# A masked dynamic depthwise convolution with GDN on one core: a new order of work on every engine, finer fetches, and a fourth quarter in halves

**Trace summary.** How to read it: one execution, slowest core, us unless ns; L and a number is a source line. 1 busy time by engine, 2 the same in 40 slices (tenths; PEclk the granted TensorE clock), 3 DMA queues, 4 the chain that set the end, 5 groups by cost and what they waited for, 6 DMA issues and landing times.

```text
span 254.6 us, 2942 instructions
## 1 busy us (share of the span) xinstructions
PE 172.9 (68%) x980; PEld 63.9 (25%) x980; DVE 185.1 (73%) x220; ACT 153.9 (60%) x164; POOL 166.8 (66%) x92
## 2 busy tenths in 40 slices
PE   0014130077786997979779979986799987979580
PEld 0011130032323432313224313231443232332120
DVE  6743129988887499899755997999459999995031
ACT  2220555846856397999734979989147657463440
POOL 2000002243868589999693997999919999999920
PEclk9999999999797999999779998999589999999886
DMA  7999999999958999799998998574805565855775
GB/s 201 240 243 234 238 243 241 243 238 241 245 161 218 314 274 341 171 344 295 335 296 244 294 294 249 153 225 115 249 6 161 171 206 139 250 149 174 216 227 187
DMA packets 17828, 57.69 MB, mean 227 GB/s; under 512 B 3859, under 2 KB 3862, under 8 KB 17814
## 3 DMA queue, kind: packets, MB, share of 16 engines
q1 hardware_dynamic: 15360, 50.93, 71.4%
q10 hardware_dynamic: 2454, 6.59, 9.9%
HBM read 26.05 MB, written 25.17 MB: 201 GB/s over the span
## 4 chain that ended last, share of the span: by engine, by line
POOL 27%; PE 25%; DVE 15%; DMA 12%; SPq 6%; issue 6%; ACT 6%; ACTq 1%; POOLq 0%
POOL work L468 19%; PE acc L398 11%; PE den L415 9%; DVE acc L430 9%; POOL work L462 8%; DMA ximg<-in_x 7%; DVE y L430 5%; DMA out_y<-work 3%; SPq L246 3%; SPq L244 3%; ACT work L350 3%; PE acc L396 2%; PE den L355 2%; DMA sqd<-work 1%; ACT pool_out L291 1%
## 5 line engine op out<-in xcount | busy, mean ns | idle before, releaser
L430 DVE SCALAR_TENSOR_TENSOR acc<-ximg,taps,acc 128x1016 f32<-128x1016 f32 x81 | 103.5, 1278 | 33.2 <-PE acc L398 21.5
L468 POOL TENSOR_TENSOR work<-y,work 128x1024 f32<-128x1024 f32 x45 | 105.7, 2367 | 25.4 <-ACT work L350 25.1
L415 PE MATMUL den<-work,gam_e 96*32 96x512 f32 x576 | 92.1, 624 | 12.8 <-issue 4.8
L462 POOL TENSOR_TENSOR work<-y 128x1024 f32<-128x1024 f32 x32 | 60.1, 1893 | 50.4 <-DVE y L449 48.3
L416 PE MATMUL den<-sqd,gam_e 96*32 96x512 f32 x192 | 91.8, 624 | 0.0
L350 ACT ACTIVATE work<-den,beta_e 128x1024 f32<-128x1024 f32 x48 | 53.0, 1107 | 28.9 <-PE den L416 28.7
L398 PE MATMUL acc<-ximg,diag 128*128 128x512 f32 (+1 forms) x120 | 64.3, 663 | 0.0
L430 DVE SCALAR_TENSOR_TENSOR y<-ximg,taps,acc 128x1016 f32<-128x1016 f32 x48 | 61.1, 1273 | 1.7
L291 ACT ACTIVATE pool_out<-ximg 128x1920 bf16<-128x1920 f32 (+2 forms) x22 | 40.8, 1856 | 20.1 <-DMA ximg<-in_x 19.4
L326 ACT ACTIVATE acc<-ximg,par_s,taps 128x1024 f32<-128x1024 f32 x33 | 39.6, 1203 | 17.0 <-DVE y L449 16.7
L415 PEld LDWEIGHTS den<-work,gam_e 96*32 96x32 f32 x576 | 24.3, 113 | 74.3 <-issue 65.1
(11 more groups left out here) (47 smaller groups left out, 44.8 us busy)
## 6 DMA issues: line engine op xcount, KB each, us to landing
out_y<-work SPq DMA_DIRECT2D x48, 384.0 KB, 3.0
ximg<-in_x SPq DMA_DIRECT2D x32, 384.0 KB, 8.8
sqd<-work ACTq DMA_DIRECT2D x48, 128.0 KB, 3.3
out_y<-work SPq DMA_DIRECT2D x48, 128.0 KB, 3.6
ximg<-in_x SPq DMA_DIRECT2D x12, 432.0 KB, 9.6
ximg<-in_x SPq DMA_DIRECT2D x36, 128.0 KB, 9.3
ximg<-in_x SPq DMA_DIRECT2D x12, 144.0 KB, 9.9
ximg<-in_x SPq DMA_DIRECT2D x4, 336.0 KB, 6.0
```

The source lines that it names most:

```text
L415: nc.tensor.matmul(den[own, n % 2, j:j + BANK], gam_e[:, own], held(n)[0:C, j:j + BANK], start=True, stop=True)
L430: return nc.vector.scalar_tensor_tensor(out=tap_to(dst, tap), in0=tap_in(n, tap), scalar=tap_w(b, s, tap), in1=tap_to(src, tap), op0=ALU.m ...
L462: nc.gpsimd.tensor_tensor(held(n), result(n), result(n), ALU.mult).then_inc(squared_pool, 1)
L468: nc.gpsimd.tensor_tensor(held(n), result(n), held(n), ALU.mult).then_inc(scaled, 1)
```

**Timings so far.**

- median of 3 runs: 253.41 us (253.33 to 254.51)
- the profiled execution's own time: 256.46 us
- its span in the profile: 254.6 us
- mean granted TensorE clock: 0.939 of full speed

**Reference program.**

```python
pooled = x.mean(axis=(2, 3))                       # 96 values
t = relu(gamma * (pooled @ w1.T - mean) * rsqrt(var + EPS) + beta)
wt = (t @ w2.T + b2).reshape(96, 1, 3, 3) * MASK   # UP_LEFT, UP, UP_RIGHT and LEFT are left
y = depthwise_conv3x3(x, wt, padding=1) + bias
out = y * rsqrt(beta_eff + gamma_eff @ (y * y))    # gamma_eff is 96 x 96, over the channels
```

**Modification.**

- `hid_place(t)` is (t-1, 0) in place of (t-2, 2). `add_halves` goes from POOL to DVE, ahead of block (t, 0) of an image's last unit.
- POOL squares slot 1 only in the units in which ACT sums a piece; in an image's last unit and in all of image 3 ACT does. POOL's squares of unit t + 1 are in the loop step that holds the scales of (t-1, 1), (t-1, 2), (t, 0).
- PE's denominators of step t are all those of unit t - 2. ACT's list has its moves and rsqrts spread between bases, squares and sums, and its `read_taps` and `diagonals` behind a square and apart from `hidden`.
- Image 1's pieces 2 to 5 wait for blocks 0 to 3. Images 2 and 3 are fetched 8 rows of a slot at a time, as `FETCHES` says, two to five units behind the block that used the room first; the stores of a step are (t-2, 1), (t-2, 2), (t-1, 0).
- The last unit (`LAST` = 45) has ACT bases and three DVE taps in every slot. Its three blocks are 96 partitions wide from the square on. The fourth quarter is a block of its own, number 48 (`FOURTH`): its result, not its squares, is moved into `fourth`, and its square, denominators, rsqrt, scale and store are done in halves, as are those of block 47.

```diff
-POOL_SQUARES = (0, 1)
+FETCHES = (((0, 0), (0, 1), (0, 2)), ((1, 0), (1, 1), (1, 2)), ((2, 0), (2, 1), (2, 2), (3, 0)), ((3, 1), (3, 2)))
+FETCH_FROM = 2
...
+    LAST = BLOCKS - SLOTS
+    FOURTH = BLOCKS
+    HALF = N // 2
+    LAST_PARTS = ((LAST, 0, N), (LAST + 1, 0, N), (LAST + 2, 0, HALF), (LAST + 2, HALF, N), (FOURTH, 0, HALF), (FOURTH, HALF, N))
...
+        def sums_pools(t):
+            return t % UNITS < TAPS_UNIT and t // UNITS < B - 1
+
         def on_pool(n):
-            return n % SLOTS in POOL_SQUARES
+            t, s = divmod(n, SLOTS)
+            return n < LAST and (s == 0 or s == 1 and sums_pools(t))
...
-            return at(t - 2, 2)
+            return at(t - 1, 0)
...
+        def load_second(sp, i):
+
+            if i >= 2:
+                sp.wait_ge(convolved, 2 * (i - 2) + 2)
+            sp.wait_ge(x_loaded[i], LOADS)
+            load_piece(sp, 1, i)
+
+        def load_next(sp, b, u, s):
+
+            last_user = (b * UNITS + u) * SLOTS + s
             sp.wait_ge(convolved, 2 * last_user + 2)
...
+        def move_fourth(act, n):
+            s = n - LAST
+            act.wait_ge(convolved, 2 * n + 2)
+            act.wait_ge(summed, LAST - SLOTS)
+            act.dma_start(fourth[s * CD:(s + 1) * CD], result(n)[C:P]).then_inc(fourth_moved, 16)
...
-            for t in range(UNITS_ALL + 3):
-                b, u = divmod(t, UNITS)
-                for s in range(SLOTS):
-                    store(sp, at(t - 3, s))
-                    if u % 2 == 1 and b < B - 2:
-                        load_next(sp, b, (u // 2) * SLOTS + s)
+                load_second(sp, i)
+            for t in range(UNITS_ALL + 1):
+                for b, u, s in fetches(t):
+                    load_next(sp, b, u, s)
+                store(sp, at(t - 2, 1))
+                store(sp, at(t - 2, 2))
+                store(sp, at(t - 1, 0))
+            for k in range(len(LAST_PARTS)):
+                store_last(sp, k)
...
-            for t in range(UNITS_ALL + 3):
+            for t in range(UNITS_ALL - 1):
                 b, u = divmod(t, UNITS)
                 chain = u == TAPS_UNIT and b < B - 1
+                move_d(act, at(t - 1, 2))
+                rsqrt(act, at(t - 2, 2))
                 pool_next(act, t, 1)
                 if chain:
                     hidden(act, b + 1, hid_place(t))
+                square(act, at(t, 1))
+                pool_next(act, t, 0)
+                if chain:
                     read_taps(act, b + 1, hid_place(t))
                     diagonals(act, b + 1)
                 base_on_act(act, at(t + 1, 0))
-                pool_next(act, t, 0)
-                rsqrt(act, at(t - 2, 2))
                 rsqrt(act, at(t - 1, 0))
-                base_on_act(act, at(t + 1, 1))
                 move_d(act, at(t, 0))
-                move_d(act, at(t, 1))
                 square(act, at(t, 2))
                 rsqrt(act, at(t - 1, 1))
-                move_d(act, at(t, 2))
+                move_d(act, at(t, 1))
+                base_on_act(act, at(t + 1, 1))
+            move_d(act, LAST - 1)
+            rsqrt(act, LAST - SLOTS - 1)
+            base_on_act(act, LAST + 2)
+            square_last(act, 0)
+            rsqrt(act, LAST - 3)
+            move_fourth(act, LAST)
+            square_last(act, 1)
+            rsqrt(act, LAST - 2)
+            move_fourth(act, LAST + 1)
+            rsqrt(act, LAST - 1)
+            rsqrt_last(act, 0)
+            move_fourth(act, LAST + 2)
+            square_last(act, 2)
+            square_last(act, 3)
+            rsqrt_last(act, 1)
+            square_last(act, 4)
+            square_last(act, 5)
+            for k in range(2, len(LAST_PARTS)):
+                rsqrt_last(act, k)
...
-                denominators(pe, at(t - 3, 2))
-                denominators(pe, at(t - 2, 0))
-                denominators(pe, at(t - 2, 1))
+                for s in range(SLOTS):
+                    denominators(pe, at(t - 2, s))
...
             for n in range(BLOCKS):
+                b, u, s = place(n)
+                if (u, s) == (TAPS_UNIT, 0) and b < B - 1:
+                    add_halves(dve, b + 1)
                 conv(dve, n)
...
-            for t in range(UNITS_ALL + 3):
-                b, u = divmod(t, UNITS)
-                if u == TAPS_UNIT and b < B - 1:
-                    add_halves(pool, b + 1)
-                scale(pool, at(t - 2, 1))
-                square_on_pool(pool, at(t, 0))
-                square_on_pool(pool, at(t, 1))
-                scale(pool, at(t - 2, 2))
-                scale(pool, at(t - 1, 0))
+            for t in range(-1, UNITS_ALL):
+                square_on_pool(pool, at(t + 1, 0))
+                scale(pool, at(t - 1, 1))
+                square_on_pool(pool, at(t + 1, 1))
+                scale(pool, at(t - 1, 2))
+                scale(pool, at(t, 0))
```

More of the change, by code:

```diff
@@ L110, in conv_gdn @@
         R = w1_s.shape[2]
+        fourth = sqd[:, 1]
         acc = ctx.enter_context(nc.psum_tensor("acc", [P, 2, N], F32))
@@ L217, in held, with last_result, last_den @@
             return work[:, n % WORKS]
+        def last_result(n):
+            return fourth if n == FOURTH else result(n)[0:C]
+        def last_den(n):
+            return sums(LAST + 1)[0:C] if n == FOURTH else den[0:C, n % 2]
         def hid_in(n):
@@ L232, in hid_place, with load_rows @@
         def hid_place(t):
-            return at(t - 2, 2)
+            return at(t - 1, 0)
+        def load_rows(sp, b, s, top, end):
+            i = PIECES.index((int(top >= CUT), s))
+            own = max(top, 1) if s == 0 else top
+            a = s * QR - 1
+            sp.dma_start(img(b)[0:C, s, own * W:end * W], flat[b, :, (a + own) * W:(a + end) * W]).then_inc(x_loaded[i], 16)
+            a = SLOTS * QR - 1
+            sp.dma_start(img(b)[C:P, s, top * W:end * W],
+                         flat[b, s * CD:(s + 1) * CD, (a + top) * W:(a + end) * W]).then_inc(x_loaded[i], 16)
         def load_piece(sp, b, i):
@@ L240, in load_piece, with fetches @@
             r0, r1 = piece_rows(h)
[L241 to L251, removed]
-            sp.wait_ge(convolved, 2 * last_user + 2)
-            sp.wait_ge(x_loaded[i], LOADS * (b + 2))
-            load_piece(sp, b + 2, i)
+            load_rows(sp, b, s, r0, r0 + UR)
+            load_rows(sp, b, s, r0 + UR, r1)
+        def load_second(sp, i):
[5 more added lines that the diff above has]
+            last_user = (b * UNITS + u) * SLOTS + s
+            sp.wait_ge(convolved, 2 * last_user + 2)
+            sp.wait_ge(x_loaded[PIECES.index((u // 2, s))], LOADS * (b + 2))
+            load_rows(sp, b + 2, s, u * UR, (u + 1) * UR if u < UNITS - 1 else ROWS)
+        def fetches(t):
+            b, k = divmod(t - FETCH_FROM, UNITS)
+            return [(b, u, s) for u, s in FETCHES[k]] if 0 <= b < B - 2 else []
         def store(sp, n):
-            if not 0 <= n < BLOCKS:
+            if not 0 <= n < LAST:
                 return
             b, u, s = place(n)
[L260 to L263, removed]
+            sp.wait_ge(scaled, n + 1)
             r = s * QR + u * UR
@@ L268, in store, with store_last, stores @@
                          held(n)[C:P]).then_inc(stored[n % WORKS], 16)
+        def store_last(sp, k):
+            n, lo, hi = LAST_PARTS[k]
+            r = (n - LAST) * QR + (UNITS - 1) * UR
+            sp.wait_ge(scaled_dve, k + 1)
+            sp.dma_start(out[B - 1, :, r + lo // W:r + hi // W, :].rearrange("c r w -> c (r w)"),
+                         held(n)[0:C, lo:hi]).then_inc(stored[n % WORKS], 16)
+        def stores(n):
+            return 2 if n < LAST else sum(n == m for m, _, _ in LAST_PARTS)
         def wait_stored(engine, n):
@@ L343, in move_d, with square_last @@
             act.dma_start(sqd[s * CD:(s + 1) * CD, t % 2], held(n)[C:P]).then_inc(d_moved[t % 2], 16)
+        def move_fourth(act, n):
[3 more added lines that the diff above has]
+            act.dma_start(fourth[s * CD:(s + 1) * CD], result(n)[C:P]).then_inc(fourth_moved, 16)
+        def square_last(act, k):
+            n, lo, hi = LAST_PARTS[k]
+            if n == FOURTH:
+                act.wait_ge(fourth_moved, 16 * SLOTS)
+            else:
+                act.wait_ge(convolved, 2 * n + 2)
+            wait_stored(act, n)
+            nc.scalar.activation(held(n)[0:C, lo:hi], last_result(n)[:, lo:hi], ACT.Square).then_inc(squared, 1)
         def rsqrt(act, n):
-            if not 0 <= n < BLOCKS:
+            if not 0 <= n < LAST:
                 return
@@ L350, in rsqrt, with rsqrt_last @@
             nc.scalar.activation(held(n), den[:, n % 2], ACT.Abs_reciprocal_sqrt, bias=beta_e[:, s:s + 1]).then_inc(normed, 1)
+        def rsqrt_last(act, k):
+            n, lo, hi = LAST_PARTS[k]
+            act.wait_ge(summed, LAST + k + 1)
+            nc.scalar.activation(held(n)[0:C, lo:hi], last_den(n)[:, lo:hi], ACT.Abs_reciprocal_sqrt,
```

(15 more changed lines are left out.)

32 lines of the change are left out of this document (17 added, 15 removed).

**Effect.** The edit saved 6.0% of the run time.

| | before | changed |
|---|---|---|
| median of 5 runs | 253.41 us (253.01 to 256.63) | 239.22 us (238.5 to 243.77) |
| ratio, 95% interval | | 0.940 [0.932, 0.948] |
| profiled execution, span | 256.46, 254.6 us | 243.77, 241.9 us |
| mean granted TensorE clock | 0.939 | 0.959 |

The account below looks back on a forecast made before the run. Waits were taken to set the time. Terms 36.7 + 11.7 + 12.5 + 8 x 11.3 + 2.3 + 53.9 + 11.7 + 16.1 = 235.3 us of span, scaled to 234.4 us; range 229 to 242.

Parts of the forecast that it names:

- the image changes: Units 3, 7 and 11: excess of 1.0, 1.0 and 0.3, 2.3 us in all; about 15 us of the gain.
- the tail: From the last tap to the end: 16.1 us against 21.5, ends 14.5 and 19; 5.4 us of the gain.
- the loaded units: Units 2 to 9, in which images 2 and 3 are fetched: 11.3 us each, about as they were.
- never late: Rival: moves are never late, so units 2 to 9 take 10.77 us each, 230.2 us in all; chance 0.2.
- queues the bound: Rival: DMA queues bound units 2 to 9 and ACT waits for pieces in units 6 and 10; 242 us, chance 0.2.
- `add_halves` costs DVE about 0.2 us each: Image changes: the add, moved to DVE, takes about 0.2 us each and finds its sums done.
- fits ahead of the base: Image changes: `hidden_sums` (1.0 to 1.44 us) fits on PE before the base when moves are quick; late moves push it about 1.
- the image change stays long: Rival: PE reaches `hidden_sums` late and the base follows at half clock, three times 4 us more, 246 us; chance 0.07.
- The round through the move: Loop from ACT's move of (t, 2) to its next base: L (the move's landing time) + 5.1 us, binding above L = 5.65.
- Unit 1: Second unit: still meets a PE that has done nothing before, so it stays at 12.5 us.
- priced at 19: Upper end of the tail, in us, if PE drops to half clock as it waits for the moves.
- ahead of the first tap: Start of the kernel: nothing before the first tap changes, 36.7 us.

Follow-up runs that it names:

- run 2: The changed kernel with the three sums of `add_halves` made by one reduction on DVE over a view of the same six columns: 231.94 us, ratio 0.919.
- run 4: The changed kernel with `add_halves` in its old form back on GpSimd, between two scales a loop step earlier than in the kernel before: 231.0 us, ratio 0.917.
- run 3: The changed kernel with `add_halves` kept and eight filler matmuls into an unused bank on PE behind `hidden_sums`: 236.0 us, ratio 0.939.
- run 8: On top of run 7, ACT's move of (t-1, 2) issued behind its rsqrt of (t-2, 2) and its first sum: 232.8 us, ratio 0.919.
- run 7: On top of run 2, the fetch of (3, 0) put ahead of (2, 1) and (2, 2): 228.1 us, ratio 0.897.
- run 1: The changed kernel again, unedited, for a second profile: 239.4 us, ratio 0.942.
- run 9: On top of run 2, `load_second` without its wait for `convolved`, so image 1's loads are not held: 232.8 us, ratio 0.916.
- run 5: The kernel before, with `add_halves` as a reduction on DVE ahead of block (t, 0): 246.0 us, no ratio could be given.
- run 6: On top of run 5, the change's loads of images 2 and 3, with (3, 0) early as in run 7: 237.9 us, ratio 0.938.

**Why the prediction was right or wrong.**

**Sign right, place half right.** The sum had about 15 us from the image changes, 5.4 from the tail and nothing from the loaded units. In the profiles the image changes gave 7.2 us, the tail 5.6, and the loaded units without an image change 2.8; units 1, 10 and 15 took 2.7 back. That 239.2 still fell between 229 and 242 is in part luck: the range was drawn for two rivals, "never late" and "queues the bound", and neither is what held the kernel up, while two errors of opposite sign partly cancelled.

**Image changes: the term that failed.** The step "`add_halves` costs DVE about 0.2 us each" took GpSimd's duration for another engine, and did not ask what runs beside it. It costs 1.66 us (run 2: 0.15 by another instruction; run 4: gone with the same instruction on GpSimd). The next step, `hidden_sums` "fits ahead of the base", was right about its time, but a delay of the block before left PE idle for 2.35 us and the base at half clock, 1.7 more (run 3 took away this part alone). That is 10.0 us over three changes against 2.3 forecast; the rival "the image change stays long" had the half clock right, but blamed a late `hidden_sums`, and gave it 0.07. Runs 2 and 4 show what blocks: a DVE instruction with two inputs from SBUF beside GpSimd's scale, which reads SBUF. The Trainium skill (SBUF — State Buffer, "Who interferes with whom") states this rule, that such a pair shares one read interface, so that the later one waits for the whole instruction, and that a `tensor_reduce` never does; the traces agree in both (nine adds of 1.73 to 1.75 us, each ending as the scale ended, and three reductions of 0.15). It spoke against this change and I had not weighed it. The tail has a second case: the first scale on DVE.

```profile
231.27 3.35 DVE L536 TENSOR_TENSOR work<-y,work 96x1024 f32<-96x1024 f32 x2 [5.26 <-ACT work L415]
```

Two such scales took 3.35 us, the longer one 2.22 and not 1.2, while GpSimd was in its last scale (227.74 to 232.41).

**Loaded units: mis-sized the other way.** Forecast 90.4 us for units 2 to 9; without the excess of two image changes they took 87.5. The round through the move was real (run 8) but its bound too high. My sum had the move of (t, 2) issued behind the start of base (t+1, 1); in run 7 it was issued 0.64 us ahead of it (94.12 against 94.76 us). That gives L + 4.4, which with L = 7.1 is still 11.5 and not the 10.8 of that unit, so the rest of the error is open. What did cost time, 1.2 us in unit 6 and 0.7 in unit 10, was the wait for a piece of `ximg`, the sign that I had given to the rival "queues are the bound"; run 7 shows that it was the order of four fetches and not the queues. Unit 1 took 13.6 in place of 12.5, as DVE waited 3.15 us for the slow base in place of 2.10; it took 11.9 to 13.6 in the profiles, and what sets when the base speeds up is not shown.

**Tail: right sum, wrong parts.** 16.0 against 16.1. PE's row:

```profile
220.18 1.07 PE L481 MATMUL den<-work,gam_e 96*32 96x512 f32 x3 [3.26 <-DMA sqd<-work]
```

PE waited for the last moves and then ran at half clock, which I had priced at 19. The length of the tail goes with how long the granted clock stays at 0.50 around these last denominators. It was 12.6 and 12.7 us where the clock did not fall (runs 4 and 2), 13.6 and 13.7 where it was low for 3.4 us (runs 8 and 7), and 15.3 to 16.0 where it was low for 6.8 us (the changed kernel, runs 1, 3 and 9). The idle time alone does not decide: it was 1.83 us in run 2 and 1.81 in run 3. So my 16.1 was 3.4 too high for a full clock, and the low one hid it: the right sum is luck.

**The sum.** +0.1 ahead of the first tap, +7.7 at image changes, +1.1 in unit 1, +0.7 in unit 10, -2.9 in units 2 to 9, -0.1 in the tail: 6.6 over the forecast span of 235.3, as measured.

**What each part of the change is worth.** The old kernel takes about 254.6 us, with the reduction on DVE 246.0 (run 5), with the new fetches as well 237.9 (run 6), and with the new lists and the new tail 228.1 (run 7). In the profiles of the last two the tail is 21.3 against 13.7 us, and from the first tap to the last 177.9 against 177.6, although unit 15 costs 0.9 more with the new tail. So the new order of ACT, PE and GpSimd as such brings about 1 us; the reduction, the fetches and the short tail bring the rest. The placing of one three-column add as a two-input instruction cost 7.5 us of it (run 2 against run 1).

**What to carry to other kernels.**

Before a small instruction is moved to another engine, read what the neighbours do at that moment: a two-input instruction on VectorE beside one on GpSimd costs the rest of GpSimd's, whatever its own size. An idle time on TensorE is to be priced with slow work behind it from about 1.6 us on: here the clock fell after some of the idle times of 1.57 to 2.74 us, and, past the first 60 us, never after one of 1.54 or less. Where loads and stores share a queue, put the load that is summed first at the head of its lot, and let no load wait in front of a store.

**What the runs showed of the hardware that was not expected.**

- A three-column add on VectorE took 1.74 us beside GpSimd's scale and 0.15 us as a reduction.
- After 60 us, the granted clock fell to 0.50 (1.2 GHz) during or soon after idle times of TensorE of 1.57 us (before), 1.63 (run 4), 1.81 (run 3), 1.90 (run 7), 2.35 and 3.26 (changed). It stayed at 1.00 after 1.54 or less, but also after 1.83 (run 2), 1.97 (run 4) and 2.74 (run 5, the tail): between these the length does not decide.
- After 9.5 us without work, 7.9 us of gapless bf16 matmuls took 0.44 us for each 512 columns, and the base behind them still began slow, while eight such matmuls behind float32 work took 1.89 us together. The granted clock reads 1.00 in the first case.
- Loads, stores and moves together went at 335 GB/s over 20 us, against 240 for loads alone at the start of the kernel before (11 to 31 us), without a longer unit.
